# The shared expert in chunks of 512 tokens, ahead of the routed blocks, and a reordered start of the second attention

## What was changed

The shared expert is computed in 6 chunks: 2 halves of 512 tokens by 3 chunks of the inner width (128, 128, 96), with the products already turned, so that no transposes are needed. All six stand ahead of the routed blocks. GpSimd makes the low parts of eight weights instead of six; the other ten are split in two parts each and spread over the first fourteen routed steps. The turned rows of a block alternate between two banks, and the expert's offset is read a step earlier. The two one-hot tables are made one after the other. In the second attention four value products move into the first heads, their low part, one weight's low part and two pieces' high and low parts move behind work that stood after them.

```diff
-FRONT = 10
-ORDER = [("s", n) for n in range(FRONT)]
-for u in range((NSH - FRONT) // 2):
-    ORDER += [("r", 2 * u), ("r", 2 * u + 1), ("s", FRONT + 2 * u), ("s", FRONT + 2 * u + 1)]
+SHARED_CHUNKS = (128, 128, 96)
+NSH = 2 * len(SHARED_CHUNKS)
-POOL_LO = 6
+POOL_LO = 8
...
 # GpSimd, in the order of the kernel before, which stays:
 # w_lo(2) to w_lo(POOL_LO - 1), wait for all of them, for zs and for idx, then the gathers
...
+                def shared_gate_up(k):                       # TensorE
+                    half, c = divmod(k, 3)
+                    rows = SHARED_CHUNKS[c]
...
+                    def product(bank, first):
+                        return three(ps[0:rows, bank, :], lambda e, a: w_sh[:, a, 2 * I_S * e + first + P * c:2 * I_S * e + first + P * c + rows],
+                                     lambda e, b: xt(b, e, HALF * half, HALF))
...
+                def shared_down(k):
...
+                    for m in range(4):
+                        o = ps[:, ACC[before][half] + m // 2, D * (m % 2):D * (m % 2) + D]
+                        for n, (a, w) in enumerate(((0, 0), (0, 1), (1, 0))):
+                            ins = t_.matmul(o, (sh_hi, sh_lo)[a][0:rows, k % 2, P * m:P * m + P],
+                                            w_sh[0:rows, w, SH_DOWN + D * c:SH_DOWN + D * c + D],
...
+                shared_gate_up(0)
+                shared_gate_up(1)
+                norm(s, 1, ACC[before][1])
+                shared_down(0)
+                shared_gate_up(2)
+                logits(s, 1)
+                shared_down(1)
+                ranks()
+                shared_gate_up(3)
+                shared_down(2)
+                shared_gate_up(4)
+                table(0)
+                table(1)
+                shared_down(3)
+                shared_gate_up(5)
+                shared_down(4)
+                shared_down(5)
+                find_expert(NSH)
+                find_expert(NSH + 1)
+                turn_x(0)
+                turn_x(1)
+                gate_up(NSH)
...
+                shared_silu(0)                               # ScalarE
+                shared_hi(0)
+                shared_silu(1)
+                expert_hi(s, 2)
+                norm(s, 1, ACC[before][1])
+                keep_z(s, 1)
+                shared_hi(1)
+                expert_hi(s, 3)
+                shared_silu(2)
+                shared_hi(2)
+                expert_hi(s, 4)
+                shared_silu(3)
+                expert_hi(s, 5)
+                shared_hi(3)
+                shared_silu(4)
+                shared_hi(4)
+                expert_hi(s, 6)
+                shared_silu(5)
+                shared_hi(5)
+                expert_hi(s, 7)
+                x_hi(0)
...
                 starts()                                     # DVE
                 places()
-                step(4)
                 hot(0)
-                step(5)
                 hot(1)
-                step(6)
+                shared_mul(3)
+                shared_lo(3)
+                shared_mul(4)
+                shared_lo(4)
                 tables()
                 experts()
-                step(7)
+                shared_mul(5)
+                shared_lo(5)
                 shifted()
-                for j in range(8, NM):
+                shared_add(0)
+                shared_add(1)
+                x_lo(0)
+                x_lo(1)
+                mul(NSH)
...
-ACT_HI = {0: (2,), 1: (3,), 2: (4,), 3: (5,)}
-ACT_HI.update({6 + 2 * (n - POOL_LO): (n,) for n in range(POOL_LO, N_W)})
-DVE_LO = {7 + 2 * (n - POOL_LO): (n,) for n in range(POOL_LO, N_W)}
+ACT_HI, DVE_LO = {}, {}
+for n in range(POOL_LO, N_W):
+    for part in range(2):
+        at = NSH + int((2 * (n - POOL_LO) + part) / 1.4)
+        ACT_HI[at - 1] = ACT_HI.get(at - 1, ()) + ((n, part),)
+        DVE_LO[at] = DVE_LO.get(at, ()) + ((n, part),)
...
-            v_lo_b(0, 0)                                     # second attention, GpSimd
             for n in range(TURNED_BY_PE, 6):
                 rot_b(n, FIRST_PIECES[n], n % 2)
-            w_lo_b(1)
...
             head(-1, 1, QPG - 2)                             # second attention, ScalarE
+            head(-1, 1, QPG - 1)
             first_high(4)
             first_high(5)
-            head(-1, 1, QPG - 1)
             all_groups(act, group)
...
-            values_b((0, 1, 2, 3))                           # second attention, TensorE
+            values_b((0, 1))
             pe.wait_ge(sem("b_xt_lo"), 4)
-            first_proj(2)
-            first_proj(3)
-            first_proj(4)
-            values_b((4, 5, 6, 7))
-            first_proj(5)
+            for n in range(2, 6):
+                first_proj(n)
+            values_b((2, 3))
```

More of the change, by code:

```diff
@@ L776, in x_lo, with shared_mul @@
                                     ALU.subtract).then_inc(sem(f"{s}_xl"), 1)
+                def shared_mul(k):
+                    dve.wait_ge(sem(f"{s}_silu"), since(s, "silu") + k + 1)
+                    dve.wait_ge(sem(f"{s}_gu"), since(s, "gu") + 2 * k + 2)
+                    if k >= 2:
+                        dve.wait_ge(sem(f"{s}_h_hi"), since(s, "h_hi") + k - 1)
+                    rows = SHARED_CHUNKS[k % 3]
+                    v.tensor_tensor(sh_h[0:rows, k % 2, :], ps[0:rows, (2 * k + 1) % 3, :], sh_sg[0:rows, k % 2, :],
+                                    ALU.mult).then_inc(sem(f"{s}_h"), 1)
@@ new lines, in shared_lo, with shared_add @@
+                def shared_lo(k):
+                    dve.wait_ge(sem(f"{s}_h_hi"), since(s, "h_hi") + k + 1)
+                    rows = SHARED_CHUNKS[k % 3]
+                    v.tensor_tensor(sh_lo[0:rows, k % 2, :], sh_h[0:rows, k % 2, :],
+                                    sh_hi[0:rows, k % 2, :].bitcast(F32), ALU.subtract).then_inc(sem(f"{s}_h_lo"), 1)
+                def shared_add(half):
+                    dve.wait_ge(sem(f"{s}_down"), since(s, "down") + 3 * half + 3)
+                    for n in range(2):
+                        tiles = slice(4 * half + 2 * n, 4 * half + 2 * n + 2)
+                        v.tensor_tensor(x[:, tiles, :], x[:, tiles, :],
+                                        ps[:, ACC[before][half] + n, :].rearrange("p (t d) -> p t d", t=2),
+                                        ALU.add).then_inc(sem(f"{s}_shx"), 1)
@@ L793, in h_lo @@
                                     ALU.subtract).then_inc(sem(f"{s}_h_lo"), 1)
[L795 to L799, removed]
                 def step(j):
-                    if j + 2 < NM and ORDER[j + 2][0] == "r":
-                        x_lo(ORDER[j + 2][1])
+                    if j + 2 < NM:
+                        x_lo(j + 2 - NSH)
                     if j + 1 < NM:
@@ L807, in step @@
                     h_lo(j)
[L808 to L811, removed]
+                    for n, part in DVE_LO.get(j, ()):
+                        w_lo(n, part)
                 v.memset(hb[:, :, I_E:P + 64], 0.0)
@@ L943, in head @@
                     elif kind == "cos":
+                        if isinstance(piece, int) and piece == 6:
+                            low_b(4, 0, FIRST_PIECES[4], 0)
+                            low_b(5, 0, FIRST_PIECES[5], 1)
                         cos_b(piece, i)
@@ L1339, in y_out @@
                     s_.copy(yb[:, u, :], ps[:, ACC[before][0] + b % 2, 0:D]).then_inc(sem(f"{s}_ye"), 1)
[L1341 to L1344, removed]
+                shared_silu(0)
[19 more added lines that the diff above has]
+                x_hi(0)
+                x_hi(1)
+                silu(NSH)
+                for n, part in ACT_HI.get(NSH - 1, ()):
+                    expert_hi(s, n, part)
+                for j in range(NSH, NM):
+                    if j + 2 < NM:
+                        x_hi(j + 2 - NSH)
                     if j + 1 < NM:
@@ L1347, in ffn @@
                     h_hi(j)
[L1348 to L1354, removed]
+                    if j > NSH:
+                        y_out(j - 1 - NSH)
+                    for n, part in ACT_HI.get(j, ()):
+                        expert_hi(s, n, part)
                     if s == "f":
@@ L1393, in v_hi_b @@
             def v_hi_b(g, gp):
+                if isinstance(g, int) and g == 0:
+                    act.wait_ge(sem("b_vout"), NT)
                 s_.copy(vst[:, gp, :, 0:DB], vb[:, g, :, :]).then_inc(sem("b_v_hi"), 1)
@@ L1705, in keep_warm, with weights @@
                                   idb[:, :].unsqueeze(1).broadcast_to([P, 4, P]), start=True, stop=True)
-                offset, held = {}, {}
-                def weights(n):
-                    pe.wait_ge(sem(f"{s}_w_lo"), since(s, "w_lo") + 2 * min(n + 1, POOL_LO))
+                offset = {}
+                def weights(n, part):
+                    if part == 0:
+                        pe.wait_ge(sem(f"{s}_w_lo"), since(s, "w_lo") + 2 * min(n + 1, POOL_LO))
                     if n >= POOL_LO:
```

(25 more changed lines are left out.)

248 lines of the change are left out of this document (141 added, 107 removed).

## The computation

```python
def _mlp(x, wg, wu, wd):
    return jax.nn.silu(x @ wg.T) * (x @ wu.T) @ wd.T
...
scores = jax.nn.softmax(x @ gate_w.T, axis=-1)          # 16 experts
topk_w, topk_idx = jax.lax.top_k(scores, K)             # K = 4
topk_w = topk_w / jnp.sum(topk_w, axis=-1, keepdims=True)
cw = jnp.zeros((T, E), x.dtype).at[jnp.arange(T)[:, None], topk_idx].add(topk_w)

def step(acc, p):
    wg, wu, wd, w = p                                   # inner width 176
    return (acc + w[:, None] * _mlp(x, wg, wu, wd), None)
y, _ = jax.lax.scan(step, jnp.zeros_like(x), (w_gate, w_up, w_down, cw.T))
return y + _mlp(hidden_states, sw_gate, sw_up, sw_down) # shared, inner width 352
```

## Baseline

| what | before |
|---|---|
| median of the runs | 1467.73 us |
| the profiled execution, its own time | 1467.08 us |
| its span | 1465.3 us |
| TensorE (PE) busy | 1307.3 us, 89% |
| VectorE (DVE) busy | 1046.6 us, 71% |
| ScalarE (ACT) busy | 851.7 us, 58% |
| GpSimd (POOL) busy | 843.0 us, 58% |
| first feed-forward, end of the output product to the last scatter | 390.6 to 570.9 us |
| first gather and first scatter issued there | 429.0 and 444.3 us |

### Profiler output for the unedited kernel

How to read it: one execution, slowest core, us unless ns; L and a number is a source line. 1 busy time by engine, 2 the same in 40 slices (tenths; PEclk the granted TensorE clock), 3 DMA queues, 4 the chain that set the end, 5 groups by cost and what they waited for, 6 DMA issues and landing times.

```text
span 1465.3 us, 28554 instructions
## 1 busy us (share of the span) xinstructions
PE 1307.3 (89%) x8118; PEld 1098.3 (75%) x8118; DVE 1046.6 (71%) x2551; ACT 851.7 (58%) x2101; POOL 843.0 (58%) x748
## 2 busy tenths in 40 slices
PE   5999999999888895979999999899999998988892
PEld 3788888888877793657777677677777778877792
DVE  5676666656667555658888888698888886677555
ACT  1444444454426553357787777677878875436552
POOL 3555555540345674267777777677778650345773
PEclk9999999999989997979999999999999999979997
DMA  3000000001335336022222222222222202336335
GB/s 118 27 27 27 27 26 26 16 9 49 114 111 195 115 103 243 10 47 57 58 55 59 55 59 55 48 48 67 54 63 52 59 1 78 107 99 203 112 105 188
DMA packets 51007, 108.88 MB, mean 74 GB/s; under 512 B 11248, under 2 KB 21040, under 8 KB 50608
## 3 DMA queue, kind: packets, MB, share of 16 engines
q1 hardware_dynamic: 39728, 80.39, 18.8%
q0 software_dynamic: 9024, 24.65, 5.6%
q10 hardware_dynamic: 2112, 2.10, 0.4%
HBM read 64.37 MB, written 15.47 MB: 54 GB/s over the span
## 4 chain that ended last, share of the span: by engine, by line
PE 45%; issue 18%; POOL 16%; DVE 12%; DMA 4%; ACT 3%; SPq 0%; POOLq 0%; DVEq 0%; ACTq 0%
PE ps L1498 30%; PE ps L1653 7%; POOL pb_odd L1132 3%; POOL yt L1132 3%; PE ps L1876 3%; DVE rb L546 2%; POOL z L1132 2%; POOL rb L1117 2%; POOL pb_low L1132 2%; DMA raw_w<-in_wx 1%; PE ps L1757 1%; PE ps L1729 1%; PE ps L1585 1%; POOL ra L1121 1%; DVE pt_lo L920 1%
## 5 line engine op out<-in xcount | busy, mean ns | idle before, releaser
L920 DVE TENSOR_TENSOR pt_lo<-ps,pt_hi 128x512 fp32r<-128x512 f32 (+3 forms) x384 | 205.5, 548 | 53.0 <-ACT pt_hi L1414 46.8
L1498 PE MATMUL ps<-kh,qh 128*128 128x512 f32 (+3 forms) x768 | 203.1, 374 | 14.0 <-ACT z L1404 7.6
L905 DVE TENSOR_REDUCE nmb<-ps 128x1 f32<-128x1024 f32 (+7 forms) x256 | 191.7, 750 | 32.7 <-PE ps L1498 31.5
L1414 ACT CAST pt_hi<-ps 128x512 fp32r<-128x512 f32 (+3 forms) x384 | 178.4, 481 | 61.0 <-PE ps L1876 55.6
L1498 PEld LDWEIGHTS ps<-kh,qh 128*128 128x128 f32 x768 | 131.5, 195 | 38.0 <-ACT z L1404 8.3
L1498 PE MATMUL ps<-pt_hi,vst 128*128 128x512 f32 (+3 forms) x384 | 156.9, 409 | 2.5 <-DVE ra L885 2.5
L1069 POOL DMA_INDIRECT z<-zbuf,gidx x94 | 96.4, 1025 | 71.8 <-DVE sidx L761 29.6
L1498 PE MATMUL ps<-pt_lo,vst 128*128 128x512 f32 (+3 forms) x384 | 132.8, 349 | 0.0
L1213 ACT ACTIVATE pa<-sma,nmax 128x192 f32<-128x192 f32 x128 | 57.3, 449 | 129.4 <-DVE nmax L583 105.3
L1034 POOL TENSOR_TENSOR pa<-pa,rinv 128x384 f32<-128x384 f32 x64 | 53.0, 828 | 130.4 <-DVE rinv L591 130.4
L1078 POOL DMA_INDIRECT ybuf<-yb,sidx x94 | 94.1, 1001 | 45.3 <-issue 26.0
(11 more groups left out here) (238 smaller groups left out, 4156.8 us busy)
## 6 DMA issues: line engine op xcount, KB each, us to landing
raw_w<-in_wx SPq DMA_DIRECT2D x36, 608.0 KB
rb<-raw SPq DMA_DIRECT2D x176, 64.0 KB, 2.0
yg<-ybuf SPq DMA_DIRECT2D x8, 1024.0 KB, 10.2
qh<-qt_hi SPq DMA_DIRECT2D x60, 128.0 KB, 2.3
qh<-qt_lo SPq DMA_DIRECT2D x60, 128.0 KB, 2.3
wa<-in_wa SPq DMA_DIRECT2D x16, 384.0 KB, 3.0
wb<-in_wb SPq DMA_DIRECT2D x8, 384.0 KB, 3.2
wo_a<-in_wo_a SPq DMA_DIRECT2D x16, 128.0 KB, 2.0
```

The source lines that it names most:

```text
L905: v.tensor_reduce(nmb[:, par, i:i + 1], ps[:, b:b + 2, :].rearrange("p b k -> p (b k)")[:, 0:P * (t + 1)], AX.X, ALU.max, negate=True).the ...
L920: v.tensor_tensor(pt_lo[:, s % 3, at], ps[:, 4 + s % 2, at], pt_hi[:, s % 3, at].bitcast(F32), ALU.subtract).then_inc(sem("b_pt_lo"), 1)
L1414: s_.copy(pt_hi[:, s % 3, at], ps[:, 4 + s % 2, at]).then_inc(sem("b_pt_hi"), 1)
L1498: return t_.matmul(o, l, r, start=start, stop=stop)
```

## Expected

GpSimd's queue of gathers and scatters was taken to bound the routed part, 119 us from the first gather. From 1467.7 us, 24 for the feed-forwards and 5 for the attention were subtracted, giving 1439 us, range 1424 to 1455.

## Timing with the edit

New time over old: 1.0044, so close to no change.

The changed kernel took 1473.34 us (1471.38 to 1477.73, five runs) against 1466.61 us for the kernel before, measured beside it (five runs too). The ratio is 1.0044, with a 95% interval of 1.0022 to 1.0065: 0.4% slower, where 1439 us was forecast.

What follows compares the result with a forecast made beforehand.

Steps and rivals of the forecast that it cites:

- a gain of 11.6 us: Each feed-forward: 20.6 us of yb waits, less 5 for the later gather and 4 of waits left, given as 12 us.
- GpSimd's own 119 us: Routed part of each feed-forward: GpSimd's gathers and scatters for 47 blocks take 119 us from the first gather.
- GpSimd's queue sets the end of the routed part: Each feed-forward: GpSimd sets the pace at 2.5 us a block; TensorE needs 2.1 us when nothing holds it.
- only 4 us of the waits would stay: Each feed-forward: of GpSimd's 20.6 us of waits for yb (block results), 4 us stay, as ten experts still stream in.
- the 24 us that the prediction had promised for the two feed-forwards: Both feed-forwards: a gain of 12 us each, twice, from GpSimd's shorter waits for block results.
- the gather would slip by 5 us: Each feed-forward: the first gather comes 5 us later, waiting for six low halves instead of four, the last behind the last shared chunk.
- the shared expert costs TensorE about 23 us instead of 30: Each feed-forward: the shared expert as 6 chunks of 512 tokens costs TensorE about 23 us instead of 30, mostly hidden.
- the attention gives 5 us: Second attention: TensorE's 7.6 us wait for the first exponentials is filled; part is given back, leaving a gain of 5 us.
- The other side: Feed-forwards: first gather slips 14 us, weights starve the first blocks, yb waits stay; 1490 us; chance of slower 0.05.
- A time about as before: Whole kernel: the outcome of the same time as the kernel before, given a chance of 0.03.

## Review

### Why the prediction was wrong

**The main cause.** The change took the shared blocks out from between the routed ones to spare GpSimd its waits for block results. Those waits stayed, since the routed blocks are also held by the stream of expert weights, which came no faster than before: one every 5.1 us in both kernels, the last at 495.1 instead of 489.1 us. And the first gather came later. In the first feed-forward GpSimd waited 20.6 us for results before and 18.1 us after, and its first gather moved from 429.0 to 436.3 us; in the second the waits were 17.7 and 17.0 us, and the gather moved from 1305.5 to 1313.4 us. With the feed-forward part alone the kernel took 1478.67 us, ratio 1.0071: 10 us lost. The reordered attention alone had 0.9976 and hides a third of that.

**The sum by its terms, first feed-forward.** The prediction had a gain of 11.6 us, the trace of the changed kernel a loss of 2.7 us. Of the 14.3 us between them, 14.1 are the waits (18.1 us where 4 were forecast) and 2.3 the gather (7.3 us later where 5 were forecast), less 2.1 us by which GpSimd's own 119 us fell.

**That GpSimd's queue sets the end of the routed part: right as a sum, not as the only limit.** In 13 traces the last scatter came 116 to 120 us after the first gather, plus the waits for results. But in all except one it also came at least 75.6 us behind the last weight's low part. An estimate says why: behind the sixteenth block, which may need the last weight, 31 blocks remain, at GpSimd's 2.5 us each some 78 us. To end sooner a kernel needs the last weight sooner, and the change brought it 6.1 us later.

**That only 4 us of the waits would stay, "because ten experts still stream in at roughly 4 us each": the step that failed.** A load takes about what was assumed (median 4.3 us from issue to landing in the changed kernel), but a weight came only every 5.1 us, since a raw buffer is loaded again only when both parts of its weight have been made; with the buffers given back by parts it came every 4.4 us and the kernel took 1457.0 us. And even the 4 us should have warned: ten weights at 4 us are 40 us, while GpSimd wants ten blocks in 25 us.

**Who passes the delay on.** The ten casts on ScalarE are written at 1.4 parts a step, so a weight has 1.4 steps, some 3 us, and ScalarE sits in its fixed order before a cast whose load hasn't landed (14.9 us from 440 to 500 us, against 0.3 us in the kernel before, which cast a weight every two steps), with the activations of ready blocks behind it. By the estimate above TensorE's wait for weight b would hold the blocks too; no run shows that by itself. With only a quarter of the bytes loaded a weight came every 4.1 us, the waits fell to 4.1 us and the ratio was 0.9903. With TensorE waiting for half the weights, all else as changed, nothing moved (1.0046): ScalarE's order is enough to hold the blocks. With that and the casts spread to 0.8 parts a step, all bytes loaded, the waits fell to 3.3 us and the ratio was 0.989, 22.6 us below the changed kernel. So what was lost isn't a slowing of the gathers by the bytes in flight. Against the kernel before that is 16 us, of which 3.5 are the attention's: about half of the 24 us that the prediction had promised for the two feed-forwards, and only with a wait that suffices for these inputs alone. The casts spread wider with the full wait can't be run, so what the casts cost by themselves isn't shown.

**That the gather would slip by 5 us: the direction right, 7.3 us measured.** The low half of the eighth weight stands behind the last shared chunk, as the prediction said. The seventh weight's cast had stood 10.9 us behind a shared chunk on ScalarE before that. With the eighth low half given to DVE the gather came 5.9 us sooner and the kernel took 1463.74 us (ratio 0.9966, 11.5 us below the changed kernel); the last weight came 3.9 us sooner in this run as well, so not all of the gain is the gather's. With the casts moved ahead on ScalarE the weights were ready 9.3 us sooner and the gather came 4.4 us sooner: GpSimd's subtractions now fell beside DVE's one-hot tables and held them up by 4 us. The kernel took 1465.43 us.

**That the shared expert costs TensorE about 23 us instead of 30: the direction right, the size not seen in the whole.** TensorE's busy time fell by 5.7 us over both feed-forwards, where 14 were forecast; the routed products took longer, at a lower granted clock (0.90 instead of 0.96 from 380 to 570 us). TensorE wasn't what ended the routed part.

**That the attention gives 5 us: right in kind, 3.5 us measured.** The wait of 7.6 us for the first exponentials went, and one of 5.4 us (6.0 us in the changed kernel) for DVE's rotation took its place.

**The other side was named, not weighed.** The prediction's sentence on how the time might rise had both parts, the late gather and the weights that starve the first blocks, with a chance of 0.05; it had the waits right, and the slip of the gather, 14 us, at twice what came. A time about as before had 0.03. Both parts could be read from the listing: a wait of GpSimd for a low half behind the last chunk, and casts of ten weights over fourteen steps where twelve had been spread over twenty-four.

**What works.** The changed kernel with seven low halves on GpSimd and the raw buffers given back by parts, so that a weight came every 4.4 us, took 1446.73 us, ratio 0.9859 (0.9837 to 0.988); with six, two casts moved ahead, one more weight made early and the buffers by parts 1446.83 us, 0.9858 (0.9838 to 0.9878). Both beat both kernels, and in both block b waits for weight b, as in the kernel before. The forecast of 1439 us wasn't reached by any run.

### What to carry to other kernels

A wait that is put down to one engine's result can have two causes in parallel; before counting it as gained, ask what else would hold the same result once the first is gone. Here it was the pace of a load stream: compare its measured interval (5.1 us a weight) with the pace at which the consumer is to run (2.5 us a block), and count from the last load to the end. If the stream is too slow, start it sooner or give its buffers back in parts. On an engine that works in written order, an instruction that waits for a DMA holds every ready one behind it, so such instructions belong no closer together than the loads come, if the consumer can wait that long.

### What the runs showed of the hardware

DVE and GpSimd hold each other up in some pairs of instructions. A 16-bit tensor-tensor of 128x768 took 0.55 us alone and 2.61 us beside GpSimd's f32 subtraction, one of 128x2048 1.22 and 3.11 us, and a one-scalar operation on 128x32 int32 0.18 and 2.27 us; they ended 0.4, 1.1 and 0.03 us behind GpSimd's instruction. In the changed kernel the same happens on the way to the gather indices:

```profile
425.74 0.19 DVE L759 TENSOR_SCALAR tile<-pick 128x48 int32<-128x48 int32 x1
425.96 2.14 DVE L760 SCALAR_TENSOR_TENSOR gidx<-tile,tb 128x48 int32<-128x48 int32 x1
```

GpSimd's subtraction ran from 425.77 to 428.03 us. The table products had ended 2.2 us sooner than before (424.75 against 426.97 us), and this instruction gave it back: the gather indices (gidx) stood at 428.1 us in both kernels. An f32 instruction of 128x512 with one operand in PSUM (hit, at 410.92 us) took 0.69 us beside the same work of GpSimd; before the change, with both operands in SBUF, it took 1.84 us. The Trainium skill, page "SBUF — State Buffer", section "Who interferes with whom", says that a DVE instruction with two SBUF inputs contends with a GpSimd instruction that reads SBUF, and that in a mode with two ports whoever issues first blocks the other for the whole instruction; the trace agrees in these cases.

TensorE's granted clock fell with its idle stretch. It was granted 1.00 from 430 to 435 us, was then idle for 6.1 us before the first gathered rows came at 440.3 us, and from 440 to 446 us it was granted 0.50 of full speed, which is 1.2 GHz (0.59 over 440 to 450 us); the kernel before, with shared blocks to run there, was granted 1.00. Six gate and up products took 2.12 us from 442.1 us on, against 1.23 us at 436.0 us in the kernel before. The Trainium skill, page "TensorE: Matmul & The Clock Gate", section "What's actually happening", has the clock gated down by idleness; the trace agrees. What this cost of the whole wasn't separated: with the relaxed wait and the casts spread wider the clock was 0.63 from 440 to 450 us, and the waits for results went all the same.
